# Graph 1's attention degrees: GpSimd sums all four source chunks before the products with ones

## The edit

A third addition for graph 1, and one set of degree products less.

GpSimd's queue gets one more 128x512 addition, of `A1[1]`'s fourth chunk into `ASUM[1]`, behind the first two. TensorE's queue loses the second degree call of graph 1; the one call that is left reads `ASUM[1]`, and waits for the sixth addition in all. VectorE's reduction waits for that call alone and reads 4 columns where it read 8.

```diff
-ADDED = (4, 3)
+ADDED = (4, 4)
...
             attention_power(0, 1)
             attention_sum(1, 1)
             attention_sum(1, 2)
+            attention_sum(1, 3)
             deviation_and_rstd(1, 0, 0)
             attention_power(1, 0)
...
             attended(0, 1, 0)
             attended(0, 1, 1)
             attention_degree(1, 0)
-            attention_degree(1, 1)
+
             kept_warm(2)
             kept_warm(2)
             kept_warm(2)
```

## The program it belongs to

```python
X = leaky_relu(node_feats @ W_lin + b_lin)
q = leaky_relu(node_feats @ W_q)
k = leaky_relu(node_feats @ W_k)
att = jax.nn.sigmoid(jnp.einsum('bxh,byh->bxy', q, k) * scale)
A = adj_matrix * att
d = jnp.sum(A, axis=-1)
d_inv_sqrt = d ** (-0.5)
d_inv_sqrt = jnp.where(jnp.isinf(d_inv_sqrt), 0.0, d_inv_sqrt)
A_norm = d_inv_sqrt[:, :, None] * A * d_inv_sqrt[:, None, :]
return jnp.einsum('bxy,byh->bxh', A_norm, X)
```

## Where the time went without the edit

| what | value |
|---|---|
| time of 3 runs | 109.64, 111.51, 111.69 us; median 111.51 |
| the profiled execution | time 109.75 us, span of its slowest core 107.2 us |
| spans of the 8 cores | 105.4 to 107.2 us |
| granted TensorE clock, by core | 0.985 to 0.996 of full speed |
| busy share TensorE, VectorE, ScalarE, GpSimd | 90%, 71%, 51%, 45% |
| chain that ended last, by engine | TensorE 55%, GpSimd 16%, VectorE 14%, issue 4%, DMA 4% |

### Profiler output for the unedited kernel

How to read it: one execution, slowest core, us unless ns; L and a number is a source line. 1 busy time by engine, 2 the same in 40 slices (tenths; PEclk the granted TensorE clock), 3 DMA queues, 4 the chain that set the end, 5 groups by cost and what they waited for, 6 DMA issues and landing times.

```text
span 107.0 us, 1875 instructions; the slowest of 8 cores (105.4 to 107.2 us)
## 1 busy us (share of the span) xinstructions
PE 96.6 (90%) x570; PEld 77.3 (72%) x570; DVE 76.3 (71%) x286; ACT 54.8 (51%) x121; POOL 48.5 (45%) x84
## 2 busy tenths in 40 slices
PE   4959999999999999999999998999899998899800
PEld 4639999999885788667764464499698987789700
DVE  3344998999307402988488933689899998999991
ACT  4119999146932405844555855540130478569820
POOL 7600000000299910405405288768803598891561
PEclk9999999999999999999999999999999999999995
DMA  2799999600000000000000000000000000000113
GB/s 82 120 282 221 301 354 304 244 0 0 0 0 3 0 6 0 0 0 0 3 0 0 0 6 3 0 0 0 0 3 0 6 0 0 0 0 3 46 52 98
DMA packets 3757, 5.72 MB, mean 53 GB/s; under 512 B 290, under 2 KB 1828, under 8 KB 3748
## 3 DMA queue, kind: packets, MB, share of 16 engines
q1 hardware_dynamic: 3748, 5.61, 18.3%
HBM read 5.09 MB, written 0.52 MB: 52 GB/s over the span
## 4 chain that ended last, share of the span: by engine, by line
PE 55%; POOL 16%; DVE 14%; issue 4%; DMA 4%; ACT 2%; SPq 1%; POOLq 1%; DVEq 0%
PE PS_CONV L1221 12%; PE PS_D L1215 11%; PE PS_D L1316 6%; PE PS_K L1221 5%; DMA X_IN<-in_xT 4%; POOL LATE L375 4%; PE PS_K L1239 4%; POOL T L415 3%; POOL SD L396 3%; PE PS_D L1427 3%; PE PS_K L1215 3%; POOL SD L391 3%; PE PS_D L1239 3%; POOL DIS L407 2%; PE PS_D L1284 2%
## 5 line engine op out<-in xcount | busy, mean ns | idle before, releaser
L380 POOL TENSOR_TENSOR WL<-LATE,WH 128x1152 fp32r<-128x1152 f32 x1 | 2.7, 2662 | 23.3 <-ACT WH L504 23.3
L1221 PE MATMUL PS_CONV<-H1H,WH 128*128 128x256 f32 x36 | 10.9, 303 | 0.0
L1221 PE MATMUL PS_CONV<-H1L,WH 128*128 128x256 f32 x36 | 10.1, 281 | 0.0
L1221 PE MATMUL PS_CONV<-H1H,WL 128*128 128x256 f32 x36 | 10.1, 281 | 0.0
L391 POOL TENSOR_TENSOR SD<-MV,POW 128x2 f32<-128x2 f32 x8 | 5.6, 699 | 9.5 <-DVE MV L780 9.4
L1228 PE MATMUL PS_D<-ONER 128*128 128x512 f32 x24 | 8.4, 489 | 1.4 <-POOL ONER L324 1.4
L885 DVE TENSOR_TENSOR A<-A,ADJ 128x512 f32<-128x512 f32 x8 | 6.1, 790 | 3.0 <-ACT A L578 3.0
L1316 PE MATMUL PS_D<-A,MSG 128*128 128x512 f32 x16 | 7.7, 593 | 0.0
L597 ACT ACTIVATE T<-T,MINUS 128x2 f32<-128x2 f32 x4 | 1.2, 296 | 12.4 <-DVE T L946 12.4
L1221 PEld LDWEIGHTS PS_CONV<-H1H,WH 128*128 128x128 f32 x36 | 6.8, 189 | 0.7 <-issue 0.5
L1221 PEld LDWEIGHTS PS_CONV<-H1L,WH 128*128 128x128 f32 x36 | 6.8, 188 | 0.7 <-issue 0.5
(11 more groups left out here) (245 smaller groups left out, 319.3 us busy)
## 6 DMA issues: line engine op xcount, KB each, us to landing
ADJ<-in_adjT SPq DMA_DIRECT2D x2, 1024.0 KB, 12.8
LATE<-in_even SPq DMA_DIRECT2D x1, 576.0 KB, 6.9
LATE<-in_gates SPq DMA_DIRECT2D x1, 576.0 KB, 12.0
LATE<-in_odd SPq DMA_DIRECT2D x2, 256.0 KB, 5.2
out<-OUT SPq DMA_DIRECT2D x3, 128.0 KB, 1.9
X_IN<-in_xT SPq DMA_DIRECT2D x2, 128.0 KB, 3.7
X_IN<-in_xT SPq DMA_DIRECT2D x1, 256.0 KB, 5.1
WF<-in_plain SPq DMA_DIRECT2D x1, 256.0 KB, 14.0
```

The lines of the kernel that those rows point to most:

```text
L1221: last = mm(out, w[:, at_col + k * P:at_col + (k + 1) * P], h[:, k:k + PH], start=(k == 0 and i == 0), stop=(k == count - 1 and i == 2))
```

## A guess before measuring

The prediction took the turns of TensorE, GpSimd and VectorE to bound the end, not TensorE's 90% busy share. The addition, 1.45 us, 1.55 with handing over, gave +1.5 us on 111.51; it stated 112.8 us, range 111.0 to 114.2.

## Timing with the edit

Run time went up by 2.8%.

The changed kernel took 113.19 us (median, runs from 112.17 to 113.59) beside 110.66 us for the kernel before; the ratio is 1.0283, with a 95% interval of 1.0213 to 1.0353. That is slower by more than 2%, about 3 us, twice the predicted loss. The ratios compare executions outside a slower state of the chip, so they are not the quotients of the medians.

What follows compares the result with a forecast made beforehand.

Steps and rivals of the forecast that it cites:

- The chain runs through the addition: Graph 1's waits from GpSimd's second sum to VectorE's reduction: the third addition comes straight behind the second, 1.55 us with handing over.
- The products taken out buy nothing: On TensorE, the fourth chunk's degree products finish while GpSimd is still adding; nothing waits for them, so their 0.95 us gains nothing.
- Nothing gives this back: Behind VectorE's reduction, moved from 74.94 to about 76.5, no later work was to recover the added wait.
- The sum of +1.5 us: Whole kernel: the added wait, put on 111.51 us, a loss of 1.4%.
- 73% for a time within 2%: Whole kernel: chance given to a time within 2% of the kernel before; 3% for faster, 24% for slower.
- the strongest way to a slower kernel: TensorE idle from 72.86 to about 75.4, its clock falling to 1.2 GHz; time near 115 us, within the 24% for slower.
- The price of the clock: Products behind TensorE's idle time, some 3 us before the next wait, take twice as long at 1.2 GHz; time near 115 us.

## Looking back

### Why the prediction was half right: the wait was sized well, and its price in clock was left out of the sum

The main cause of the loss is twofold, and both halves come from the one added instruction. GpSimd's third addition stands in graph 1's chain of waits and costs 1.4 us on every core; in the longer wait TensorE stands idle, and its clock then falls to half speed on most cores, which costs those cores another 0.8 to 2.5 us. On the slowest core of the traced execution the two were 1.41 and 1.18 us. The kernel's time is that of its slowest core. The ratio was 1.028 (1.021 to 1.035), about 3 us.

"The stretch" is below the time on one core from the start of GpSimd's first addition of graph 1 to the third layer's first products on PS_CONV, and "warming products" are products that nobody reads.

- **The chain runs through the addition: right.** From the first addition of graph 1 to VectorE's reduction of the degrees the slowest core took 4.47 us before and 5.88 after, 1.41 us more, where 1.55 was forecast. The third addition was taken as 1.45 us, because VectorE would be busy beside most of it, and took 1.27: VectorE was busy, but not with products of two inputs in SBUF (the last section has the rows). With the idle time filled by warming products, which leaves the addition alone, the stretch grew from 11.43 to 12.88 us on every core, 1.45 us.
- **The products taken out buy nothing: right.** Taken out without the addition, so that the degrees leave out a chunk, they left the stretch at 11.42 us and the time at 0.997 (0.993 to 1.001). Kept in place with the addition made, they did not hold the clock either: six of eight cores still lost it.
- **"Nothing gives this back": right for the wait.** Where the clock stayed up, the 1.4 us were all still there 12.8 us after the first addition (12.84 us on core 4 of the changed kernel beside 11.42 before).
- **The sum of +1.5 us and 73% for a time within 2%: this is the step that failed.** The fall of the clock was priced as the strongest way to a slower kernel, within a chance of 24%, and stood at nothing in the sum. It was the common case. TensorE had idled 2.23 us and the granted clock went from 1.00 to 0.50 on seven of eight cores of the changed kernel, and on five of eight in a second trace. With so many cores at half clock the slowest was one of them in both traces. On the core that ended last the fall was worth 1.18 us, beside 1.41 for the addition.
- **That 113.19 us lay in the range of 111.0 to 114.2, 0.4 us from the 112.8 forecast: luck.** The sum started from 111.51 us, the median of three executions of which two, 111.51 and 111.69, were about 2 us longer than the third, 109.64; a fourth took 109.80. The measured ratio is over the two short ones. From their mean, 109.7, the same +1.5 us gives 111.2, where the change took 112.9 (the mean of the three executions that the ratio uses). A start that was 1.8 us too high stood in for the missing clock. (By its own terms the sum was 113.0 and not 112.8.)
- **The price of the clock, once it falls: too high.** Some 3 us of products were to take twice as long, for a time near 115 us (by the sum it would be 116.0). In the traced execution the five cores whose degree products still took 1.05 us lost 0.8 to 1.2 us over core 4, which kept its clock (13.68 to 14.08 us beside 12.84). The two whose degree products were slowed as well, to 1.53 and 1.86 us, lost 2.4 to 2.5 (15.20 and 15.30 us); there VectorE's reduction, which waits for these products, came later too.

What shows that the idle time does it, and not the addition as such, is the kernel before with the six warming products left out that stand between the degree and the attended products. TensorE idled 1.88 us there, all eight cores fell to half clock, and the stretch grew by 1.55 to 2.48 us with no addition made; the ratio was 1.025 (1.013 to 1.037). The other half of the proof is the changed kernel with eight warming products ahead of the degree call: full clock on all cores in two traces, and no spread among them (12.87 to 12.89 us). Its time, 1.020 (1.009 to 1.032, and 1.0198 when measured again), was below the change's but is not cleanly apart from it. That the whole kernel gains by the warming is therefore not shown.

The granted clock took the levels 1.00 and 0.50 here; values between, such as 0.68, are averages over windows in which it switched. The Trainium skill's page "TensorE: Matmul & The Clock Gate", section "What's actually happening", says the same of its two levels and adds that the monitor behind them runs freely and is not reset at a kernel's start, so that the point of a switch varies. The traces agree that the point varies: of cores 2 and 4 of one execution, with the same queue and the same 2.24 us of idle time, one fell within the degree products and the other not at all. What decided between them is not shown by any run here.

The pair of slowest cores, before and after, is 3.9 us apart in span (107.2 and 111.1). The stretch gives 2.59 of it (14.03 - 11.44) and another 1.38 us is only that core 5 began graph 1's additions at 71.85 us and not at 70.47; up to there the two kernels have the same instructions, and the cores of one execution began them 1.6 us apart before and 3.0 after. Read from two spans, that scatter of the start would have been put down to the change.

### What to carry to other kernels

When a change lengthens a wait of TensorE, price the wait and the clock behind it as two terms, and put the second into the sum, not the tail: here 0.83 us of idle time cost nothing, and 1.45 to 2.23 us were followed by a fall of the clock on five to eight of eight cores. A kernel that runs as slow as its slowest core pays when most cores lose the clock, whichever they are. Before an engine is given work "that it has time for", see whether the others wait for its next result, and if a wait must grow, try warming products that nobody reads in it (they kept the clock on all cores here, though the kernel's time didn't clearly show it); compare cores by a stretch between two of their own instructions, since their starts scatter by more than the effect.

### What the runs showed of the hardware that was not expected

- The fall can come late. On core 5 the clock was 1.00 through the 2.23 us of idle time and for over 2 us of work behind it, and then 0.50 for about 3.5 us while TensorE was busy. The slow products lie behind the idle time, not beside it. On core 7 of the same execution the clock was down before the idle time had ended: its mean was 0.52 over 74 to 75 us, so it was at half for nearly all of that, and the degree products began at 74.25.
- Eight products of one column did not keep the clock up. They stood, 0.95 us long, ahead of 1.45 us of idle time when the addition was made with the products kept, and six cores fell; eight warming products of 512 columns in that place, 2.09 us long, left 0.42 us of idle time and kept it on all cores. The two differ in what was streamed and in the idle time left, and no run parts them.
- An addition of 128x512 on GpSimd took 1.65, 1.54 and 1.27 us in first, second and third place of one queue, within 0.01 us on all cores. It is not the place that shows in the rows, but what VectorE was running when the addition began. These are rows of the kernel before (slowest core, start us, us):

```profile
60.95 1.64 POOL L375 TENSOR_TENSOR LATE<-A 128x512 f32<-128x512 f32 x1 [2.04 <-DVE A L885]
62.08 1.06 DVE L885 TENSOR_TENSOR A<-A,ADJ 128x512 f32<-128x512 f32 x1 [0.61 <-ACT A L578]
62.73 1.54 POOL L375 TENSOR_TENSOR LATE<-LATE,A 128x512 f32<-128x512 f32 x1
64.74 1.26 POOL L375 TENSOR_TENSOR LATE<-LATE,A 128x512 f32<-128x512 f32 x1 [0.47 <-POOL LATE L375]
65.58 0.97 DVE L885 TENSOR_TENSOR A<-A,ADJ 128x512 f32<-128x512 f32 x1 [2.45 <-ACT A L578]
```

  The addition at 62.73 began while VectorE's product of two tensors in SBUF still ran, and ended 1.13 us after it (64.27 and 63.14). The addition at 64.74 began with VectorE idle and took 1.26, though such a product began before its end. The product in turn ended 0.55 us after the addition that was running when it began, both times (63.14 after 62.59, 66.55 after 66.00). So in these rows the one that began later ended as if it had waited for the other. The Trainium skill's "GPSIMD Engine Reference", section "Specifications", says that GpSimd shares its SBUF interfaces with VectorE, with contention where VectorE has two SBUF inputs; the rows agree with that, but no run here took it apart. In the changed kernel the third addition of graph 1 met only statistics, with one input, and took 1.27.
